# Cross-attention with a feed-forward layer: order of the prologue and the first batch, and four moves on another DMA queue

## What was changed

SyncE loads the second pair of weight chunks ahead of the first batch's x, and the other two pairs behind it; 12 of the 16 moves of the probabilities stay with SyncE, and ScalarE issues the last four, after the high part of v's tile 3. In the first batch ScalarE takes v's first tile and the first probabilities ahead of the norms of batch 1; GpSimd makes the low parts of the value weights; VectorE makes the sums of u in three places, takes the statistics of batch 1 before the third low part of g, and makes the sums of the final weights and the first maximum ahead of the turns. In every batch VectorE's wait for q_dot_set stands before the means and no longer before the statistics.

```diff
--- before.py
+++ after.py
@@ -305,6 +305,13 @@
             for b in range(B):
                 step(b // 3, b % 3, first=(b == 0), last=(b == B - 1))
 
+        def block_move(blocks, whole, a, d):
+
+
+            to = full(whole[d * Q:(d + 1) * Q, :, :]).rearrange(
+                "p c (j a r) -> p (c j) a r", j=NT, a=NQ)[:, :, a, :]
+            return to, blocks[a * Q:(a + 1) * Q, d, :, :, :].rearrange("p c j r -> p (c j) r")
+
         block = stack.enter_context(nc.Block())
 
         @block.sync
@@ -320,22 +327,19 @@
                 sp.dma_start(ctx_raw[:, :, :], ctxT[b].rearrange("(c p) s -> p c s", p=P)
                              ).then_inc(ctx_in, DMA)
 
-            def move_blocks(blocks, whole, landed):
-
-
-                for a in range(NQ):
+            def move_blocks(blocks, whole, landed, quadrants=range(NQ)):
+                for a in quadrants:
                     for d in range(NQ):
-                        to = full(whole[d * Q:(d + 1) * Q, :, :]).rearrange(
-                            "p c (j a r) -> p (c j) a r", j=NT, a=NQ)[:, :, a, :]
-                        sp.dma_start(to, blocks[a * Q:(a + 1) * Q, d, :, :, :].rearrange("p c j r -> p (c j) r")
-                                     ).then_inc(landed, DMA)
-
-            for c in range(NT):
-                load_wqk(c)
-                if c < 2:
-                    load_x(0, 0, 2 * c)
-                    load_x(0, 0, 2 * c + 1)
+                        to, blocks_ = block_move(blocks, whole, a, d)
+                        sp.dma_start(to, blocks_).then_inc(landed, DMA)
+
+            load_wqk(0)
+            load_wqk(1)
+            for j in range(NT):
+                load_x(0, 0, j)
+            load_wqk(2)
             sp.dma_start(bk_col[:, :], bk_column).then_inc(bk_col_in, DMA)
+            load_wqk(3)
             sp.dma_start(ld3T_sb, lora_down3T).then_inc(lora_in, DMA)
             sp.dma_start(lu3_sb, lora_up3).then_inc(lora_in, DMA)
             sp.dma_start(down_sb, down_aux).then_inc(lora_in, DMA)
@@ -377,7 +381,8 @@
                     move_blocks(xn_blocks, xnT_lo, xnT_in)
                 if not first:
                     sp.wait_ge(p_turned, count(b - 1, NT - 1))
-                    move_blocks(rows_blocks, pT_lo, pT_in)
+
+                    move_blocks(rows_blocks, pT_lo, pT_in, range(NQ - 1))
                 if not first and not last:
                     sp.wait_ge(ctx_lo_set, count(b, NT - 1))
                     load_ctx(b + 1)
@@ -531,11 +536,15 @@
                     hi_of_wv(3)
                 hi_of_g(2)
                 hi_of_g(3)
+                if first:
+                    hi_of_v(0)
+                    probabilities(0)
                 if not last:
                     for j in range(NT):
                         norm_of_x(b + 1, next_slot, j)
-                hi_of_v(0)
-                probabilities(0)
+                if not first:
+                    hi_of_v(0)
+                    probabilities(0)
                 if not first:
                     hi_of_quarter(A11)
                     hi_of_quarter(A12)
@@ -570,6 +579,11 @@
                 else:
                     hi_of_sum(S4, whole_S4, SUM_S4)
                 hi_of_v(3)
+                if not first:
+                    act.wait_ge(p_turned, count(b - 1, NT - 1))
+                    for d in range(NQ):
+                        to, blocks_ = block_move(rows_blocks, pT_lo, NQ - 1, d)
+                        act.dma_start(to, blocks_).then_inc(pT_in, DMA)
                 if not last:
                     for c in range(NT):
                         hi_of_xn(c)
@@ -640,6 +654,11 @@
                 pool.tensor_tensor(ctx_lo[:, c, :], ctx_raw[:, c, :], full(ctx_hi[:, c, :]), ALU.subtract
                                    ).then_inc(ctx_lo_set, 1)
 
+            def lo_of_wv(c):
+                pool.wait_ge(wv_hi_set, c + 1)
+                pool.tensor_tensor(wv_lo[:, c, :], wvT_raw[:, c, :], full(wv_hi[:, c, :]), ALU.subtract
+                                   ).then_inc(wv_lo_set, 1)
+
             def lo_of_xn(b, c):
                 pool.wait_ge(xnT_hi_set, count(b, c))
                 pool.tensor_tensor(xnT_lo[:, c, :], full(xnT_lo[:, c, :]), full(xnT_hi[:, c, :]), ALU.subtract
@@ -729,6 +748,8 @@
                 for c in range(NT):
                     lo_of_ctx(b, c)
                 if first:
+                    for c in range(NT):
+                        lo_of_wv(c)
                     pool.wait_ge(g_bias_set, NT + 1)
                     q_dot_bk_of(b, slot)
                 if not last:
@@ -853,38 +874,10 @@
                 lo_of(wq_lo[:, e, :], wq_raw[:, e, :], wq_hi[:, e, :], wqk_lo_set[e])
                 dve.wait_ge(wqk_hi_set, 2 * e + 2)
                 lo_of(wk_lo[:, e, :], wk_raw[:, e, :], wk_hi[:, e, :], wqk_lo_set[e])
-                if e < 2:
-                    stats_of_x(0, 0, 2 * e)
-                    stats_of_x(0, 0, 2 * e + 1)
                 if e == 1:
+                    for j in range(NT):
+                        stats_of_x(0, 0, j)
                     means_of_x(0)
-
-            dve.wait_ge(offset_set, 1)
-            dve.wait_ge(warmed, 1)
-            for j in range(2, NT):
-                dve.tensor_scalar(row[:, j, :], x_sb[:, 0, j, :], rstd[:, j:j + 1], offset[:, j:j + 1],
-                                  ALU.mult, ALU.add).then_inc(first_xn_set[1], 1)
-
-            def lo_of_m(c):
-                dve.wait_ge(m_hi_set, c + 1)
-                lo_of(m_lo[:, c, :], bank_m[c][:, :], m_hi[:, c, :], m_lo_set)
-
-            def first_lo_of_xn(n):
-                j = XNT_ORDER[n]
-                dve.wait_ge(xnT_hi_set, n + 1)
-                lo_of(xnT_lo[:, :, tile(j)], spread(bank_xnT[j]), xnT_hi[:, :, tile(j)], xnT_lo_set)
-
-            lo_of_m(0)
-            first_lo_of_xn(0)
-            lo_of_m(1)
-            first_lo_of_xn(1)
-            first_lo_of_xn(2)
-            first_lo_of_xn(3)
-            lo_of_m(2)
-            lo_of_m(3)
-            for half in first_xn_set:
-                dve.wait_ge(half, 2)
-            dve.sem_inc(xn_set, NT)
 
             def sum_of_u(e):
                 wq_rows, bk_rows_ = wq_raw[:, e, :], bk_col[:, e:e + 1]
@@ -896,6 +889,35 @@
                     dve.scalar_tensor_tensor(u_sums, wq_rows, bk_rows_, u_sums, ALU.mult, ALU.add
                                              ).then_inc(u_summed, 1)
 
+            dve.wait_ge(offset_set, 1)
+            dve.wait_ge(warmed, 1)
+            for j in range(2, NT):
+                dve.tensor_scalar(row[:, j, :], x_sb[:, 0, j, :], rstd[:, j:j + 1], offset[:, j:j + 1],
+                                  ALU.mult, ALU.add).then_inc(first_xn_set[1], 1)
+            sum_of_u(0)
+
+            def lo_of_m(c):
+                dve.wait_ge(m_hi_set, c + 1)
+                lo_of(m_lo[:, c, :], bank_m[c][:, :], m_hi[:, c, :], m_lo_set)
+
+            def first_lo_of_xn(n):
+                j = XNT_ORDER[n]
+                dve.wait_ge(xnT_hi_set, n + 1)
+                lo_of(xnT_lo[:, :, tile(j)], spread(bank_xnT[j]), xnT_hi[:, :, tile(j)], xnT_lo_set)
+
+            lo_of_m(0)
+            first_lo_of_xn(0)
+            lo_of_m(1)
+            first_lo_of_xn(1)
+            first_lo_of_xn(2)
+            first_lo_of_xn(3)
+            lo_of_m(2)
+            lo_of_m(3)
+            sum_of_u(1)
+            for half in first_xn_set:
+                dve.wait_ge(half, 2)
+            dve.sem_inc(xn_set, NT)
+
             def rows_of_u():
                 dve.wait_ge(u_done, 1)
 
@@ -916,10 +938,6 @@
                     dve.wait_ge(wf_done, c + 1)
                     dve.tensor_tensor(wfT_raw[:, c, :], bank_wf[c][:, :], wfT_raw[:, c, :], ALU.add
                                       ).then_inc(wf_sum, 1)
-
-            def lo_of_wv(c):
-                dve.wait_ge(wv_hi_set, c + 1)
-                lo_of(wv_lo[:, c, :], wvT_raw[:, c, :], wv_hi[:, c, :], wv_lo_set)
 
             def inverse_sum(b, j):
                 dve.wait_ge(p_set, count(b, j))
@@ -1012,13 +1030,12 @@
 
                 def stats_of_next(j):
                     if not last:
-                        if j == 0:
-
-                            dve.wait_ge(q_dot_set, b + 1)
                         stats_of_x(b + 1, next_slot, j)
 
                 def means_of_next():
                     if not last:
+
+                        dve.wait_ge(q_dot_set, b + 1)
                         means_of_x(b + 1)
 
                 def turn_next(j):
@@ -1041,8 +1058,8 @@
                         dot_of_x(b + 1, next_slot, j, products)
 
                 if first:
-                    for e in range(NT):
-                        sum_of_u(e)
+                    sum_of_u(2)
+                    sum_of_u(3)
                     dve.wait_ge(g_bias_set, NT)
                 if not first:
                     x1_and_its_stats(b - 1, past_slot, 0)
@@ -1063,33 +1080,28 @@
                 if first:
                     rows_of_u()
```

(27 more changed lines are left out.)

## The program it belongs to

```python
def xattn(query, key, value):                 # key = value = ctx
    q = query @ Wq.T + bq;  k = key @ Wk.T + bk;  v = value @ Wv.T + bv
    return softmax(q @ k.T) @ v
def ffn(h):
    return h @ W.T + b + h @ (up_aux @ (lora_up @ (lora_down @ down_aux))).T
x = x + xattn(layernorm(x), ctx, ctx)
x = x + ffn(layernorm(x))
```

## The kernel as it stood

| | before |
|---|---|
| median of 3 runs | 1753.96 us (1753.52 to 1754.57) |
| profiled execution, its own time | 1754.86 us |
| its span | 1753.0 us |
| PE (TensorE) busy | 1743.6 us (99%) |
| DVE (VectorE) busy | 1392.0 us (79%) |
| POOL (GpSimd) busy | 1173.0 us (67%) |
| ACT (ScalarE) busy | 793.4 us (45%) |
| chain of work that ended last | PE 98%, DVE 1% |
| granted TensorE clock | 1.00 |

### Profiler output for the unedited kernel

One profiled execution on the slowest core, in us unless ns is written; L12 is line 12 of the kernel. 1 busy time (PEld: TensorE's weight loads), 2 busy tenths in 40 slices (PEclk: granted clock), 3 DMA queues, 4 the chain that ended last, 5 costly groups with the idle time before them and its releaser, 6 DMA issues.

```text
span 1753.0 us, 28957 instructions
## 1 busy us (share of the span) xinstructions
PE 1743.6 (99%) x8932; PEld 1494.2 (85%) x8932; DVE 1392.0 (79%) x2741; ACT 793.4 (45%) x1408; POOL 1173.0 (67%) x1201
## 2 busy tenths in 40 slices
PE   9999999999999999999999999999999999999999
PEld 7788888888888888888888888888888888888888
DVE  7888887878877788878778787788787887878855
ACT  5544544444444445444444444454444544444432
POOL 3867767666776677666666766776667667666764
DMA  7355454554455554555544555455555555554532
GB/s 248 64 129 121 95 122 123 125 131 96 115 123 123 130 113 98 123 125 124 134 90 117 123 123 133 99 110 122 125 122 123 96 123 124 123 134 97 111 82 73
DMA packets 843491, 206.56 MB, mean 118 GB/s; under 512 B 790862, under 2 KB 791118, under 8 KB 843364
## 3 DMA queue, kind: packets, MB, share of 16 engines
q1 hardware_dynamic: 843364, 204.94, 50.1%
HBM read 73.75 MB, written 33.55 MB: 61 GB/s over the span
## 4 chain that ended last, share of the span: by engine, by line
PE 98%; DVE 1%; ACT 0%; DMA 0%; issue 0%; SPq 0%; POOL 0%; ACTq 0%; DVEq 0%; POOLq 0%
PE bank_gv L1175 13%; PE bank_gv L1176 13%; PE bank_gv L1177 13%; PE bank_af L1175 7%; PE bank_af L1176 7%; PE bank_af L1177 7%; PE bank_s L1176 6%; PE bank_s L1175 6%; PE bank_s L1177 6%; PE bank_s L1195 6%; PE bank_s L1194 6%; PE bank_s L1192 6%; DVE xn_blocks L896 0%; PE bank_s L1182 0%; DMA x_sb<-in_wk 0%; PE bank_gv L1234 0%
## 5 line engine op out<-in xcount | busy, mean ns | idle before, releaser
L645 POOL TENSOR_TENSOR xnT_lo<-xnT_lo,xnT_hi 128x512 fp32r<-128x512 f32 x124 | 156.3, 1293 | 173.9 <-DVE gT_lo L790 173.9
L843 DVE TENSOR_TENSOR x_sb<-bank_s,x_sb 128x512 f32<-128x512 f32 x217 | 146.9, 689 | 96.2 <-PE bank_s L1195 94.8
L462 ACT ACTIVATE row<-x_sb,offset,rstd 128x512 f32<-128x512 f32 x128 | 104.0, 813 | 257.7 <-POOL offset L666 257.4
L1175 PE MATMUL bank_af<-v_hi,gT_hi 128*128 128x512 f32 x512 | 199.9, 390 | 1.7 <-issue 1.7
L1175 PE MATMUL bank_s<-ctx_hi,gT_hi 128*128 128x512 f32 x512 | 199.4, 389 | 1.6 <-DVE rows_blocks L917 1.6
L1175 PE MATMUL bank_gv<-xnT_hi,m_hi 128*128 128x512 f32 x512 | 199.8, 390 | 0.0
L1176 PE MATMUL bank_af<-v_lo,gT_hi 128*128 128x512 f32 x512 | 199.6, 390 | 0.0
L1175 PE MATMUL bank_gv<-wv_hi,ctx_hi 128*128 128x512 f32 x512 | 199.5, 390 | 0.0
L1177 PE MATMUL bank_af<-v_hi,gT_lo 128*128 128x512 f32 x512 | 199.2, 389 | 0.0
L1177 PE MATMUL bank_gv<-wv_hi,ctx_lo 128*128 128x512 f32 x512 | 199.2, 389 | 0.0
L1177 PE MATMUL bank_gv<-xnT_hi,m_lo 128*128 128x512 f32 x512 | 199.2, 389 | 0.0
(11 more groups left out here) (176 smaller groups left out, 4690.0 us busy)
## 6 DMA issues: line engine op xcount, KB each, us to landing
x_sb<-in_x SPq DMA_DIRECT2D x128, 256.0 KB, 3.4
ctx_raw<-in_ctxT SPq DMA_DIRECT2D x32, 1024.0 KB, 5.6
out<-x_sb SPq DMA_DIRECT2D x127, 256.0 KB, 2.3
xnT_lo<-xn_blocks SPq DMA_DIRECT2D x496, 64.0 KB, 2.1
x1T_lo<-rows_blocks SPq DMA_DIRECT2D x496, 64.0 KB, 2.1
gT_lo<-rows_blocks SPq DMA_DIRECT2D x496, 64.0 KB, 2.1
x_sb<-in_wq SPq DMA_DIRECT2D x4, 256.0 KB, 4.5
x_sb<-in_wk SPq DMA_DIRECT2D x4, 256.0 KB, 4.8
```

The lines of the kernel that those rows point to most:

```text
L462: act.activation(row[:, j % 2, :], x_sb[:, slot, j, :], ACT.Identity, bias=offset1[:, j:j + 1], scale=rstd1[:, j:j + 1]).then_inc(xn1_set, 1)
L645: pool.tensor_tensor(xnT_lo[:, c, :], full(xnT_lo[:, c, :]), full(xnT_hi[:, c, :]), ALU.subtract).then_inc(xnT_lo_set, 1)
L843: dve.tensor_tensor(y, halves(bank_), y, ALU.add).then_inc(f_taken, 1)
L1175: pe.matmul(bank_[:, :], l_hi, r_hi, start=(c == 0), stop=False)
```

## Timing with the edit

The edit hardly moved the run time (-0.15%).

The kernel after took 1752.24 us (median of 20 runs, 1751.04 to 1753.55) against 1754.61 us before in the same comparison (20 runs, 1752.87 to 1757.27). The ratio is 0.9985, with a 95% interval of 0.9979 to 0.9992: 2.4 us less, by the two medians. The runs also lie closer together, within 2.5 us instead of 4.4 us.

A forecast was written before the change was run, and what follows sets the result against it. TensorE was taken to bound the kernel, leaving only waits of the prologue and first batch to win. Waits removed, 3.3 us, less 0.8 us given back, made 2.5 us: 1751.4 us, range 1749.8 to 1754.0 us.

The forecast's parts named there:

- the step that was ruled out: Repeated batches: handing four of sixteen moves of the probabilities to ScalarE was expected to leave their cost unchanged.
- the little that is left falls after the last product: From 120 us on: TensorE busy 1629.14 of 1633.00 us, the remainder after its last product, so nothing to win there.
- the weight sums: Prologue, third and fourth scores tile: wait of 1.6 us for late sums of the final weights, expected to mostly go.
- the sums of u: Prologue and first batch: wait of 0.7 us at the product with these sums, expected to mostly go.
- the first probabilities: First batch: wait of 1.0 us at the first transpose of the probabilities, expected to mostly go.
- the 0.8 us wait in front of the weight products: Prologue: counted as no gain, since the wait only moves behind the second weight chunk.
- What was given back: Prologue and first batch: new delays caused by the reordering, 0.8 us in all, subtracted from the gain.
- GpSimd's low parts of the value weights: Prologue: four more low parts end near 36.3 us, and TensorE waits about 0.3 us for the fourth.
- two causes together: First batch: statistics ahead of g's third low part, and four turns ahead of the second maximum, may add 0.5 us.
- The way to slower: Repeated batches: ScalarE's four moves land too late for the first output product; 31 waits of 0.2 us, 1757.6 us; slower: 0.07.

## Looking back

### Why the prediction was right in its sum and wrong in its terms

The prediction said 1751.4 us, a gain of 2.5 us, all of it from the prologue and the first batch, and 69% for a change within 0.2%. The gain was 2.4 us (1754.61 to 1752.24 us, ratio 0.9985, interval 0.9979 to 0.9992). The sum was met by two misses of opposite sign, and that is luck.

**The main cause is the step that was ruled out.** The prediction held that the repeated batches are bound by TensorE and cost what they cost now, so that moving four of sixteen DMA issues to ScalarE brings nothing. With these moves alone put into the kernel before, it took 1752.93 us instead of 1754.60 us, 1.7 us less and over half of the whole gain. In the profiles the stretch from the first feed-forward product to the last batch's output fell from 1621.14 to 1618.67 us, in the kernel after and in the one with the moves alone. Before, SyncE issued 48 moves of about 0.67 us in a row in each batch, and the last of them released the probabilities only 1.45 to 3.12 us ahead of the product that needs them, where 1.45 us is the least that there can be and anything later makes TensorE wait. In three batches of the profiled execution that happened: waits of 0.41, 0.38 and 0.92 us, each costing about 0.25 us beyond its length, which makes the 2.47 us. In two of them the last move landed after 4.0 us instead of 2.1 us; in the first the issues themselves ended late. With four issues on ScalarE the lead is 4.12 us in most batches and no batch waits.

**What was misread.** 1629.14 us busy of 1633.00 us was read as "the little that is left falls after the last product". It was 3.86 us, and 1.30 us of it lay at 599 and 922 us; the third wait, at 116 us, lay in front of the stretch that was read, which began at 120 us. The list of TensorE's waits had all three in its first line, which the prediction does not use: 1.7 us for "issue", in three pieces. "Issue" there means only that the profile found no releaser. A wait that comes in three batches of 31 is also the sign of a lead that is nearly gone: with three of the sixteen moves issued in halves, and so the last one 1.98 us later, all 31 batches waited, 36.7 us in all, and the kernel before took 1802.5 us; the kernel after with the same delay took 1751.95 us.

**The order of the prologue gave about 1.0 us and not 2.5 us.** The removed waits were sized rightly: those for the weight sums (1.6 us), the sums of u (0.7 us) and the first probabilities (1.0 us) are gone, the 0.8 us wait in front of the weight products only moved behind the second chunk (0.6 us), and TensorE began the first transpose of the probabilities 2.1 us sooner. What was given back was put too low, at 0.8 us; it was 2.0 us. Of this the forecast had 0.3 us for GpSimd's low parts of the value weights, which ended at 36.85 us and held nothing up, and 0.5 us for two causes together that cost 1.40 us: the second transpose waited 0.66 us for the second exponential, which now stands behind the four turns, and the first product of v waited 0.74 us for the third low part of g. That one stood behind the statistics of batch 1 on VectorE (timeline of the kernel after):

```profile
32.15 2.47 DVE L819 BATCH_NORM_STATS2 stats<-x_sb 128x6 f32<-128x512 f32 x4
34.66 1.41 DVE L1012 SCALAR_TENSOR_TENSOR gT_lo<-bank_gv,g_bias,gT_hi 128x512 fp32r<-128x512 f32 x2
```

Two more, which the forecast did not have, came in the first output product and in batch 1's g (0.38 and 0.22 us). And the first product of g began 0.85 us later than before, since the third weight chunk was begun at 10.90 instead of 10.24 us. That is not the order's doing as far as the runs show: four kernels with the old order began it at 10.24, 10.95, 10.13 and 10.64 us, four with the new one at 10.90, 10.51, 10.48 and 10.46 us. By the first feed-forward product 0.32 us were left in this execution, but over all profiled executions it came at 104.77 to 105.49 us with the old order and at 103.82 to 104.94 us with the new one, 1.0 us sooner on the mean of four each. With the new order alone, and all sixteen moves on SyncE, the kernel took 1753.66 us, ratio 0.9994 (0.9985 to 1.0003): a gain of 0.9 us, which by the times alone is not told from none.

**The way to slower** was that ScalarE reaches its moves too late. It did begin them only behind the high part of v's fourth tile, 9.9 us ahead of the output product:

```profile
534.10 2.93 ACTq L586 DMA_DIRECT2D gT_lo<-rows_blocks  x4
```

But the moves landed early enough for the lead of 4.12 us.

The Trainium skill, DMA: Bandwidth & Descriptors, section "Issuing engines are not separate DMA queues", says that DMAs issued from several engines run on the same 16 DMA engines, and that starting them on several saves only the time of issuing, usually small beside the DMA. The traces agree that the transfers gain nothing: a move landed in 2.1 us from SyncE and in 2.2 us from ScalarE, and what was saved was issuing. But that time is not small here, 0.67 us beside a landing of 2.1 us, and 33 us in one row in a batch of 53.6 us. The Trainium skill, Perfetto Trace Analysis, section "DMA Optimizations", says that balancing the DMAs over the engines that can issue them may help if descriptor generation is the bottleneck, which shows in an engine that looks busy with issuing rather than in DMA time. The traces agree: SyncE issued in one row while the 16 DMA engines were busy for 0.51 of the time from 100 to 1700 us.

What made the last move of two batches land late (4.0 us where 2.1 us is the rule), and the issues of the third take longer, was not tried and stays open, as does how often it happens in executions without a profile. The spread of the times fits with it but does not show it: 2.1 to 4.4 us for the kernel before and the one with the order alone, 1.3 to 2.5 us for the kernel after, the one with the moves alone, and the kernel after with three moves in halves.

### What to carry to other kernels

Where the bounding engine is 99.8% busy, read the few waits that are left one by one with their times, and ask of each how much lead the other batches had; a wait in 3 of 31 batches is a margin that has run out, and an engine that only issues DMAs can be the one that ran it out. Count the issues of the DMA queue in a row times the time of one, and set them against the batch. And judge a forecast by its terms: this one had the gain right within 0.1 us by two errors that cancelled.

### What the runs showed of the hardware

The issue of a block move cost the same 0.66 us whole (64 KB) and halved (32 KB): cutting a move in two doubled its issue time. Landing times hardly changed, 2.1 and 1.9 us.

Short waits can cost more than they last. Waits of 0.2 to 1.9 us, one in every batch, left the granted clock over the span at 0.997 (waits 36.7 us, time 48 us more); three of the 31, of 1.76, 1.89 and 1.80 us, were followed by 3.4 us at the lower of the two levels, and another of 1.80 us was not. Waits of 2.2 to 4.3 us brought it to 0.967 (waits 95.1 us, time 151 us more): the clock fell to the lower level, for 3.4 us or for 6.8 us, at 30 of the 31.
